# Mixture of experts in a fused decoder: experts chosen in two halves of the tokens, gates applied ten steps behind, first half normalised before the product's last tile

### What does this kernel compute?

```python
logits = tokens @ router_weight.T              # 1024 tokens, 32 experts
scores = sigmoid(logits); sfc = scores + router_bias
grp = sfc.reshape(T, 4, 8)
_, gidx = top_k(top_k(grp, 2)[0].sum(-1), 2)   # two of four groups
tmp = where(mask_of(gidx) > 0, sfc, 0.0)
_, topk_idx = top_k(tmp, 4)                    # four experts
topk_w = scores[topk_idx]; topk_w = topk_w / (topk_w.sum(-1) + 1e-20) * 2.5
hidden = silu(tokens @ gate_w[e].T) * (tokens @ up_w[e].T)     # for every e
mixed = sum over chosen e of topk_w[e] * (hidden @ down_w[e].T)
out = mixed + shared_expert(tokens)
```

### Which lines change?

`LAG` goes from 8 to 10, with two more buffers for hidden units (`hid` and `outT` move in SBUF to make room). In layers 0 and 2 the choice runs once for each half of the tokens: the first half in steps 2 to 9, the second in pieces during the steps from `LAG` on; the weights are turned and moved to SBUF by halves, too. Layer 1 keeps one choice for all tokens (`whole`). Where the norm in front has no `Front` (layers 1 and 2), the second half's projection is summed in bank 5 instead of bank 3, TensorE turns the first half ahead of the projection's last tile, the five filler products (identity times `pick`) are left out, and VectorE normalises the first half before it takes the second sum. Of `choose`, only layer 2's is shown.

```diff
     def leave(self):
         self.FRONT, self.TURNED = (4, 6), (0, None, 6, None)
+        if not self.front:
+            self.SUM = (2, 5)
         return self
...
     def product_second(self, pe):
         if self.front:
             pe.wait_ge(self.front_act.sem, self.front_act.at(1))
-        for _ in self.add_up(pe, 1):
-            pass
+        yield from self.add_up(pe, 1)
...
         self.own_stats(dve, 0, 0)
-        self.own_sum(dve, 1)
+        if self.front:
+            self.own_sum(dve, 1)
         self.own_norm(dve, 0, 0)
+        if not self.front:
+            self.own_sum(dve, 1)
         self.own_stats(dve, 0, 1)
         self.own_norm(dve, 0, 1)
...
-    N, LAG = len(steps), 8
+    N, LAG = len(steps), 10
     NB = LAG + 2
-    FIRST = 2 if prior else 0
+    FIRST = 2
+    sets = [range(NT)] if routing.whole else [range(ST), range(ST, NT)]
...
-    hid = c.big1(3 * TOK, NB * S).rearrange("p (z t) -> p z t", z=NB)
+    hid = c.big1(2 * TOK, NB * S).rearrange("p (z t) -> p z t", z=NB)
...
-            def turn_weights():
-                pe.wait_ge(cw_ready.sem, cw_ready.at(1))
+            def turn_weights(i):
+                pe.wait_ge(cw_ready.sem, cw_ready.at(i + 1))
                 to = c.bank[7][0:96, :].bitcast(BF16)
-                for t in range(NT):
+                for t in sets[i]:
...
-            if prior:
-                prior.front_second(pe)
-                prior.product_second(pe)
+            prior.front_second(pe)
+            product = prior.product_second(pe)
+            if prior.front:
+                for _ in product:
+                    pass
                 for _ in range(5):
                     nc.tensor.matmul(c.bank[5][:, :], c.ident_bf[:], c.pick.rearrange("p j m -> p (j m)"), start=True, stop=True)
-                prior.turn_half(pe, 0)
-                prior.await_moved(pe, 0)
+            else:
+                for _ in range(ST - 1):
+                    next(product)
+            prior.turn_half(pe, 0)
+            for _ in product:
+                pass
+            prior.await_moved(pe, 0)
...
-                if s == (LAG + FIRST) // 2:
+                if s == 5:
                     routing.count(pe)
-                if s == LAG - 1:
-                    turn_weights()
+                for i in range(len(sets)):
+                    if s == LAG - 1 + i * n:
+                        turn_weights(i)
+                    if s == LAG + i * n:
+                        pe.wait_ge(cw_moved.sem, cw_moved.at(i + 1))
                 if s == LAG:
-                    pe.wait_ge(cw_moved.sem, cw_moved.at(1))
...
-                if s == LAG:
-                    act.wait_ge(cw_turned.sem, cw_turned.at(1))
-                    nc.scalar.copy(c.cwT[:, :], c.bank[7][0:96, :].bitcast(BF16)).then_inc(cw_moved.up(), 1)
+                for i, tiles in enumerate(sets):
+                    if s == LAG + i * n:
+                        cols = slice(tiles[0] * P, (tiles[-1] + 1) * P)
+                        act.wait_ge(cw_turned.sem, cw_turned.at(i + 1))
+                        nc.scalar.copy(c.cwT[:, cols], c.bank[7][0:96, :].bitcast(BF16)[:, cols]).then_inc(cw_moved.up(), 1)
...
-            choice = routing.choose(dve, pick_ready)
+            choices = [routing.choose(dve, pick_ready, tiles) for tiles in sets]
...
                 if FIRST <= s < LAG - 1:
-                    for _ in range(2 if FIRST and s > FIRST + 2 else 1):
-                        chosen = next(choice, chosen)
-                if s == LAG - 1:
-                    for chosen in choice:
-                        pass
-                    chosen.then_inc(cw_ready.up(), 1)
+                    for _ in range(2 if s > FIRST + 2 else 1):
+                        chosen = next(choices[0], chosen)
+                if LAG <= s < n + LAG - 1 and len(sets) == 2:
+                    chosen = next(choices[1], chosen)
+                for i, choice in enumerate(choices):
+                    if s == LAG - 1 + i * n:
+                        for chosen in choice:
+                            pass
+                        chosen.then_inc(cw_ready.up(), 1)
...
-    for t in range(NT):
+    for t in tiles:
         last = nc.vector.max(c.top_v[:, t, :], values[:, t, 0:E])
...
-    def choose(dve, pick_ready):
-        nc.vector.memset(gs[:], -3.0e38)
-        dve.wait_ge(scored.sem, scored.at(1))
-        seq(dve, step, nc.vector.tensor_tensor(sfc, sc, c.m("L2_bias").unsqueeze(1).broadcast_to([P, NT, E]), ALU.add))
-        for t in range(NT):
+    def choose(dve, pick_ready, tiles):
+        ts, n = slice(tiles[0], tiles[-1] + 1), len(tiles)
+        if tiles[0] == 0:
+            nc.vector.memset(gs[:], -3.0e38)
+            dve.wait_ge(scored.sem, scored.at(1))
+            seq(dve, step, nc.vector.tensor_tensor(sfc, sc, c.m("L2_bias").unsqueeze(1).broadcast_to([P, NT, E]), ALU.add))
+        for t in tiles:
             for g in range(NG):
                 last = nc.vector.max(gtop[:, t, g, :], sfc[:, t, g * PG:(g + 1) * PG])
-            if t == NT // 2:
-                yield
...
-        seq(dve, step, one_hot(c, E, top[:, :, 0], sel))
+        mine, other, total, inverse = sel[:, ts], tmp[:, ts], c.small8[:, 0, ts], c.small8[:, 1, ts]
+        seq(dve, step, one_hot(c, E, top[:, ts, 0], mine))
         for i in range(1, 4):
-            seq(dve, step, one_hot(c, E, top[:, :, i], tmp))
-            seq(dve, step, nc.vector.tensor_tensor(sel, sel, tmp, ALU.add))
...
+            seq(dve, step, one_hot(c, E, top[:, ts, i], other))
+            seq(dve, step, nc.vector.tensor_tensor(mine, mine, other, ALU.add))
+            if i == 2:
+                yield
...
-        c.outT, c.xnT = c.big1(2 * TOK, TOK), c.big1(0, TOK)
+        c.outT, c.xnT = c.big1(TOK, TOK), c.big1(0, TOK)
```

More of the change, by code:

```diff
@@ L391, in pe_rest @@
         self.front_second(pe)
-        self.product_second(pe)
+        for _ in self.product_second(pe):
+            pass
         for pair in range(NT // 2 if final.turned else 0):
@@ L971, in _ @@
                     project(pe, n)
-                prior.product_second(pe)
+                for _ in prior.product_second(pe):
+                    pass
                 for n in range(min(2, early), early):
@@ L1445, in cross_attention_8, with moe @@
                        finish=lambda: Norms(c, product_of(c, c.yT8, wo), [norm], c.X, row=bo, front=Front(c.Y8, c.yT8[:, 0])), **kwargs)
-Routing = namedtuple("Routing", "score choose count besides")
-def moe(c, srcT, router, E, parts, picks, fill, mix, outT, routing, load=None, prior=None, loads=()):
+Routing = namedtuple("Routing", "score choose count besides whole", defaults=(False,))
+def moe(c, srcT, router, E, parts, picks, fill, mix, outT, routing, prior, loads=()):
     nc = c.nc
@@ L1479, in moe @@
     with nc.Block() as block:
-        if load:
-            block.sync(load)
         @block.tensor
@@ L1531, in _ @@
                 pe.wait_ge(c.loaded[pack], 16)
-            if prior:
-                prior.front_second(pe)
-                prior.product_second(pe)
+            prior.front_second(pe)
[3 more added lines that the diff above has]
+                    pass
                 for _ in range(5):
                     nc.tensor.matmul(c.bank[5][:, :], c.ident_bf[:], c.pick.rearrange("p j m -> p (j m)"), start=True, stop=True)
-                prior.turn_half(pe, 0)
-                prior.await_moved(pe, 0)
+            else:
[3 more added lines that the diff above has]
+            for _ in product:
+                pass
+            prior.await_moved(pe, 0)
             for s in range(N + LAG + 1):
                 if s == FIRST:
-                    if prior:
-                        prior.turn_half(pe, 1)
-                        prior.await_moved(pe, 1)
+                    prior.turn_half(pe, 1)
+                    prior.await_moved(pe, 1)
                     logits()
@@ L1560, in _ @@
         def _(act):
-            if prior:
-                prior.move_front(act)
-                prior.move_half(act, 0)
+            prior.move_front(act)
+            prior.move_half(act, 0)
             for s, (half, k) in enumerate(steps):
                 m = parts[k][0].shape[1]
-                if prior and s == 1:
+                if s == 1:
                     prior.move_half(act, 1)
                 routing.score(act, s - FIRST, logits_ready)
-                if s == LAG:
-                    act.wait_ge(cw_turned.sem, cw_turned.at(1))
-                    nc.scalar.copy(c.cwT[:, :], c.bank[7][0:96, :].bitcast(BF16)).then_inc(cw_moved.up(), 1)
+                for i, tiles in enumerate(sets):
[3 more added lines that the diff above has]
+                        nc.scalar.copy(c.cwT[:, cols], c.bank[7][0:96, :].bitcast(BF16)[:, cols]).then_inc(cw_moved.up(), 1)
                 act.wait_ge(gate_ready.sem, gate_ready.at(2 * s + 1))
@@ L1610, in weight @@
```

(103 more changed lines are left out.)

### Where does the old version spend its time?

One profiled execution on the slowest core, in us unless ns is written; L12 is line 12 of the kernel. 1 busy time (PEld: TensorE's weight loads), 2 busy tenths in 40 slices (PEclk: granted clock), 3 DMA queues, 4 the chain that ended last, 5 costly groups with the idle time before them and its releaser, 6 DMA issues. The chain is left out here.

```text
span 1743.9 us, 22357 instructions
## 1 busy us (share of the span) xinstructions
PE 1486.2 (85%) x8381; PEld 706.8 (41%) x8381; DVE 1064.1 (61%) x2615; ACT 648.2 (37%) x936; POOL 220.5 (13%) x231
## 2 busy tenths in 40 slices
PE   2998889986777899998979998997988599995985
PEld 2233344434533444455433333463437333343353
DVE  6797554458946677745445963655464747745355
ACT  3465532223333033324424664431220345542431
POOL 3000010010001434431000000010000203331000
PEclk9899989987888899999988999998985689997788
DMA  5000000030000100000020000000010000000000
GB/s 211 1 1 1 1 1 0 1 139 4 1 1 1 48 1 1 1 1 1 1 106 1 2 1 1 1 1 1 0 73 1 1 1 2 1 2 1 1 1 13
DMA packets 4076, 27.17 MB, mean 16 GB/s; under 512 B 384, under 2 KB 2432, under 8 KB 2944
## 3 DMA queue, kind: packets, MB, share of 16 engines
q1 hardware_dynamic: 2912, 25.22, 3.6%
q10 hardware_dynamic: 1056, 0.52, 0.1%
HBM read 25.21 MB, written 0.52 MB: 15 GB/s over the span
## 5 line engine op out<-in xcount | busy, mean ns | idle before, releaser
L890 DVE TENSOR_REDUCE maxima<-banks 128x1 f32<-128x512 f32 (+4 forms) x640 | 363.0, 604 | 110.5 <-PE banks L737 103.6
L1049 ACT ACTIVATE big<-banks 128x1024 f32<-128x1024 f32 (+2 forms) x320 | 294.4, 960 | 264.4 <-PE banks L780 94.1
L765 PE MATMUL banks<-big 32*128 32x512 f32 (+6 forms) x1280 | 231.5, 611 | 16.9 <-DVE big L911 12.6
L737 PE MATMUL banks<-big 32*128 32x77 bf16 (+6 forms) x1024 | 157.6, 294 | 21.9 <-ACT big L238 5.4
L1601 DVE TENSOR_TENSOR big<-big,banks 128x512 f32<-128x512 f32 (+1 forms) x116 | 79.7, 687 | 149.7 <-PE banks L1493 138.0
L803 PE MATMUL banks<-big,v_heads 128*9 128x512 f32 (+7 forms) x1024 | 160.4, 573 | 6.3 <-ACT heads_out L950 3.2
L1576 ACT ACTIVATE big<-banks 128x512 f32<-128x512 f32 (+1 forms) x116 | 69.1, 596 | 169.1 <-PE banks L1492 169.0
L737 PEld LDWEIGHTS banks<-big 32*128 32x128 bf16 (+1 forms) x1024 | 56.7, 96 | 181.6 <-DVE maxima L890 94.3
L548 POOL TENSOR_TENSOR rstd<-mean_var,minus_half 128x4 f32<-128x4 f32 x34 | 35.7, 1049 | 739.1 <-DVE mean_var L469 739.1
L1523 PE MATMUL banks<-big,moe_weights 128*128 128x512 f32 (+1 forms) x232 | 118.9, 597 | 3.0 <-ACT big L1584 2.6
L765 PEld LDWEIGHTS banks<-big 32*128 32x128 f32 (+3 forms) x1280 | 72.6, 177 | 69.9 <-ACT big L1049 23.5
(11 more groups left out here) (425 smaller groups left out, 2206.1 us busy)
## 6 DMA issues: line engine op xcount, KB each, us to landing
moe_weights<-in_moe SPq DMA_DIRECT2D x1, 4864.0 KB, 14.5
moe_weights<-in_moe SPq DMA_DIRECT2D x1, 4768.0 KB, 22.8
moe_weights<-in_moe SPq DMA_DIRECT2D x1, 3264.0 KB, 10.7
moe_weights<-in_l3x SPq DMA_DIRECT2D x1, 3072.0 KB, 10.2
late_weights<-in_l2x SPq DMA_DIRECT2D x1, 2048.0 KB, 7.8
moe_weights<-in_l SPq DMA_DIRECT2D x1, 1234.0 KB, 13.2
rows<-in_rows SPq DMA_DIRECT2D x1, 1152.0 KB, 8.1
late_weights<-in_turned SPq DMA_DIRECT2D x1, 1152.0 KB, 17.7
```

Source lines behind the costliest of these rows:

```text
L737: last = nc.tensor.matmul(RING[n % NR][:, x * klen:x * klen + last_key(t)], q[rows, t * P:(t + 1) * P], ks[rows, 0:last_key(t)], start=Tru ...
L765: last = nc.tensor.matmul(SC[pair % 2][0:size, j % 2, n0:S], ks[rows, i * P:i * P + size], q[rows, n0:S], start=True, stop=turned)
L890: nc.vector.tensor_reduce(dst, src, AX_X, ALU.max).then_inc(ring_free.up(), 1)
L1049: nc.scalar.activation(E[pair % NEP][0:size, :, n0:S], SC[pair % 2][0:size, :, n0:S], ACT.Exp, scale=scale).then_inc(exp_ready.up(), 1)
```

### What were the times without the change?

| | before |
|---|---|
| median of 3 runs (lowest to highest) | 1746.14 us (1744.54 to 1747.24) |
| profiled execution | 1745.67 us |
| its span | 1743.9 us |
| TensorE (PE) busy | 1486.2 us, 85% |
| VectorE (DVE) busy | 1064.1 us, 61% |
| ScalarE (ACT) busy | 648.2 us, 37% |
| GpSimd (POOL) busy | 220.5 us, 13% |
| mean granted TensorE clock | 0.912 |

### Did it help?

Change in run time: -0.29%.

The changed kernel takes 1742.05 us (median of 9 runs, 1737.02 to 1742.71); the kernel before took 1745.79 us (9 runs, 1743.89 to 1747.24). The ratio is 0.9971, 95% interval 0.9961 to 0.9981: faster, but by 3.7 us where 11.5 us were forecast. The profiled execution took 1741.38 us, its span is 1739.6 us, the mean granted TensorE clock 0.912, as before. TensorE is busy for 1485.8 us (85%), VectorE for 1068.8 us (61%).

A forecast was written before the change was run, and what follows sets the result against it. TensorE should set the pace but waits for VectorE's choice of experts at the entry of the three expert stages. Savings of 10 + 0.6 + 0.6 + 0.3 = 11.5 us give about 1735 us, range 1731 to 1741.

The forecast's parts named there:

- Layer 2's choice: Layer 2's expert stage: first ten up steps end near 1186.3 instead of about 1196.6, 10 us gained, clock's fall included.
- The second half's choice: Steps after the first ten: some 10 us more VectorE work fits in eleven pieces of about 1 us, counted as nothing.
- The earlier first half: Entry of layers 1 and 2: the second half's chain moves forward by 0.3 us only, 0.3 us saved in each.
- its unlikely slow ending: Second choice paid in full (10.5 us), clock drops for two up steps (3.4 us): about 1749 us; chance of slower 0.03.
- Layer 1's longer lag: Layer 1's expert stage, which keeps its whole choice: perhaps 0.3 us saved.
- Layer 0: Layer 0's expert stage: about 0.9 us of TensorE idle time from the choice, 0.6 us counted as saved.

The follow-up runs named there:

- the lag alone: Kernel before with only the lag raised from eight to ten, old entry and one choice for all tokens kept: 1739.23 us, ratio 0.9955.
- the four variants: Changed kernel with old entry 1735.67 us, with wait filled 1736.19, with old entry and one choice for all tokens 1739.23; kernel before with new entry 1749.78.

### Why was the prediction wrong?

The change was forecast at 1735 us and took 1742.05 us. The main cause is a fall of TensorE's clock that the new order of the entry brings about in layers 1 and 2. There TensorE turns the first half of the tokens earlier and then waits idle for the second. With the old entry put back and all else changed the kernel takes 1735.67 us; with the new entry kept and its idle wait filled by products that compute nothing it takes 1736.19 us.

- **Layer 2's choice, forecast at 10 us: right.** VectorE's choice of experts kept TensorE idle for 8.17 us, after which the clock had fallen (0.74 over 20 us). With ten steps of lag and a choice for half of the tokens, and the old entry, the stage is 9.8 us shorter (133.32 to 123.51 us): the first ten up steps end 34.1 us after the stage's start, where 34.3 us were forecast and 44.6 us stood before. About half comes from the lag alone (4.96 us).
- **The second half's choice, forecast to cost nothing: right.** In 55 us of steady flow VectorE's busy time rose from 24.76 to 30.14 us, TensorE's stayed at 54.82 us.
- **The earlier first half, forecast to save 0.3 us in each of layers 1 and 2: this step failed.** It was reckoned as a shift along the chain only. The shift came: with the wait filled the logits start 0.35 and 0.59 us earlier after the stage's start than before, and run at full clock. The prediction saw that TensorE would start its two up steps some 2.6 us earlier and then need a second half that comes hardly earlier; in its sum it counted nothing for the idle wait that this opens and for the clock behind it. The wait is 2.01 us in layer 1 and 2.65 us in layer 2; the granted clock over the 13 us around it goes from 1.00 to 0.74, sixteen logits products take 3.38 us in place of 1.95, and the next up products almost twice as long. Against the old entry the stages lose 2.83 and 2.74 us, so the term is +5.6 us in place of -0.6. The clock's fall stood in the prediction only as part of its unlikely slow ending, once, at 3.4 us. Before, five filler products and the wait for both sums stood ahead of the first up step, and the second half was ready when two steps were done.
- **Layer 1's longer lag, forecast to save 0.3 us: wrong in sign.** With the old entry the stage is 0.7 us longer (126.22 to 126.91 us; 126.90 us in the kernel with one choice for all tokens, whose layer 1 is the same). TensorE waits 1.23 us, not 0.49 us, for ScalarE to move the turned weights, but its other waits in this part of the stage shrink, and all of them together grow from 2.99 to 3.12 us only. Where the rest of the 0.7 us comes from is not shown.
- **Layer 0, forecast to save 0.6 us: not seen.** The stretch that holds it took 328.40 us, before 328.49.

The sum of what was measured: -9.8 + 5.6 + 0.7 = -3.5 us in the stages of layers 1 and 2, of -4.3 us between the two profiled spans.

The section "HAM oscillation — how this bites in real kernels" of the Trainium skill's page "TensorE: Matmul & The Clock Gate" tells of a kernel in which TensorE waits for a transfer between bursts of matmuls, is throttled again, and starts the next burst at the low clock. The trace agrees, with logits products of 3.39 us after the wait in layer 2 and of 1.97 us where it was filled; but the waits here were for VectorE, and 2.01 and 2.65 us, shorter than the ones in that section, were enough.

One thing stays open: two of the nine runs of the changed kernel took 1737.0 and 1737.3 us, at a mean granted clock of 0.915 in place of 0.909 to 0.912. In the other direction, one of the four runs with the wait filled took 1741.5 us, at 0.910. None of these left a trace; whether the clock held or fell at an entry there isn't known.

### What carries over to other kernels?

When work is moved to an earlier place, find the next wait on the same engine: what cannot follow turns the gain into an idle time there, and on TensorE that idle time can cost more than was won, since the matmuls behind it can run at half the clock for a while (sixteen products 3.38 us in place of 1.95). Look at the granted clock of the stretch behind every new wait; filler products that compute nothing are a cheap way to learn whether the clock is the cause, and here were worth about 3 us for each wait (3.18 and 3.33 us). A serial choice on VectorE leaves the critical path when its consumer is put off and its data are halved, each for about half of the gain.

### What did the runs show of the hardware that was not expected?

An idle wait of 2.01 us, with 0.66 us of transposes and another 1.18 us of waiting behind it, was enough for the clock to fall, after 11 us in which TensorE had been busy nearly throughout; cut to 0.29 us by fillers, with the same 1.18 us behind it, it was not. The loss is the same in both layers, about 3 us: some 1.4 us on the logits and the rest on the up products behind them.

The fall is not certain, though. In the middle of layer 1 TensorE waits 2.01 us for ScalarE in the kernel before, the changed one and the four variants. In five of these six profiles the clock fell behind that wait (up products of 1.9 us); in the sixth, the kernel before with the new entry alone, it held (1.02 us), which gave back 1.7 us. What decides isn't shown. It also means that the kernel before already pays for one such fall in layer 1.

The wait at the entry ends when VectorE has normalised the second half. In layer 2 that takes 2.65 us, where the same work on the first half took 1.12 us (1.62 and 0.87 us in layer 1); GpSimd makes a copy of 1.89 us (1.03 us) at that time. No run shows whether moving the copy would shorten the wait.
